# Cross-attention with folded weights: another order of the loads and of the first pairs' work

### What is the reference?

```python
def _cma(x1, x2, ...):                       # once with audio, once with video
    x1n, x2n = _ln(x1, ln1_g, ln1_b), _ln(x2, ln2_g, ln2_b)
    q, k, v = x1n @ Wq + bq, x2n @ Wk + bk, x2n @ Wv + bv
    attn = softmax(einsum('bqe,bke->bqk', q, k) * e ** -0.5)
    return einsum('bqk,bke->bqe', attn, v) @ Wo + bo

# text: (64, 128, 256); audio, video: (64, 128, 128); Wq: 256x256; Wk, Wv: 128x256; fc_W: 256x256
output = _cma(text, audio, ...) + _cma(text, video, ...) + text
return _ln(output, ln_g, ln_b) @ fc_W + fc_b + output
```

### What does the change do?

The sync engine issues Wk before x of pair 0 and Wv behind it, ahead of the contexts of pair 0, and Wo ahead of pair 1. x of pair 0 has its own semaphore, and GpSimd makes its scale and offset in a chain of five operations on two columns; a second chain does the contexts' four columns. So all later counts of chains are one higher. On VectorE, k2T stands in front of the statistics of pair 0 and the low half of M in front of those of pair 1. On ScalarE, v2T and the high half of M follow q2T directly. On TensorE, the first half of o follows M directly, the second half comes in front of u of pair 0, and the turning of pair 0's contexts goes behind that u.

```diff
@@ -167,6 +167,7 @@
         hi_made, lo_made = sem("hi_made"), sem("lo_made")
 
 
+        x_first_in, x_first_bn_done = sem("x_first_in"), sem("x_first_bn_done")
         loaded = [sem(f"loaded{s}") for s in range(X_RING)]
         stored = [sem(f"stored{s}") for s in range(2)]
         mixed_in, turned_ready = [sem(f"mixed_in{s}") for s in range(2)], sem("turned_ready")
@@ -209,6 +210,14 @@
 
             return p + 5
 
+        def chains(k):
+
+            return k + 2
+
+        def loads(p):
+
+            return 48 * (p // X_RING + 1) - (16 if p % X_RING == 0 else 0)
+
         def mixes(p):
 
             return 64 * ((p - TURNED_ON_PE) // 2 + 1)
@@ -256,7 +265,8 @@
                 wait_pairs(sp, cn_ready, p - RING + 1)
                 wait_pairs(sp, y_ready, p - X_RING + 1)
                 arrived = loaded[p % X_RING]
-                sp.dma_start(x_ring[:, p % X_RING], x_pairs[p]).then_inc(arrived, 16)
+                if p > 0:
+                    sp.dma_start(x_ring[:, p % X_RING], x_pairs[p]).then_inc(arrived, 16)
                 sp.dma_start(raw[:, p % RING, 0], c_pairs[p]).then_inc(arrived, 16)
                 sp.dma_start(raw[:, p % RING, 1], f_pairs[p]).then_inc(arrived, 16)
 
@@ -295,9 +305,10 @@
                 if TURNED_ON_PE <= t + 2 < PAIRS:
                     write_blocks(t + 2)
 
-            def load_wkv():
-                for i in range(2):
-                    sp.dma_start(wkv[:, :, i, :], w_kv[:, i].rearrange("a p e -> p a e")).then_inc(wkv_in[i], 16)
+            def load_wkv_x():
+                sp.dma_start(wkv[:, :, 0, :], w_kv[:, 0].rearrange("a p e -> p a e")).then_inc(wkv_in[0], 16)
+                sp.dma_start(x_ring[:, 0], x_pairs[0]).then_inc(x_first_in, 16)
+                sp.dma_start(wkv[:, :, 1, :], w_kv[:, 1].rearrange("a p e -> p a e")).then_inc(wkv_in[1], 16)
 
             def load_wo():
                 sp.dma_start(rows[:, :, :], bias_rows).then_inc(rows_in, 16)
@@ -306,7 +317,8 @@
             def load_wf():
                 sp.dma_start(wf[:, :, :], fc_w.rearrange("(k p) d -> p k d", p=P)).then_inc(wf_in, 16)
 
-            run_periods(period, 4, 5, before={-4: load_wkv, -3: load_wo, -2: load_wf})
+            load_wkv_x()
+            run_periods(period, 4, 5, before={-4: load_wo, -2: load_wf})
             for s in range(2):
                 sp.wait_ge(stored[s], 16 * (PAIRS // 2 + s))
 
@@ -328,7 +340,10 @@
                 w, r, cols = k % 2, k % RING, slice(first, after)
                 wait_pairs(pool, xn_ready, min(k - 3, PAIRS))
                 wait_pairs(pool, yn_ready, k - 8)
-                if first < 6:
+                n = chains(k) if after > 2 else 1
+                if after == 2:
+                    pool.wait_ge(x_first_bn_done, 1)
+                elif first < 6:
                     pool.wait_ge(in_bn_done, k + 1)
                 squares = stats[:, w].rearrange("p i b s -> p (i b) s")[:, cols, 2]
                 mean = stats[:, w].rearrange("p i b s -> p (i b) s")[:, cols, 1]
@@ -339,18 +354,18 @@
                 elif after > 6:
                     pool.wait_ge(y_bn_done, k - y_chain(0) + 1)
                 pool.tensor_tensor(var_eps[:, w, cols], squares, add, ALU.add).then_inc(var_done, 1)
-                pool.wait_ge(var_done, k + 1)
+                pool.wait_ge(var_done, n)
                 pool.tensor_tensor(power[:, w, cols], var_eps[:, w, cols], minus_half[:, cols], ALU.pow).then_inc(power_done, 1)
-                pool.wait_ge(power_done, k + 1)
+                pool.wait_ge(power_done, n)
                 pool.tensor_tensor(rstd[:, r, cols], power[:, w, cols], root, ALU.mult).then_inc(rstd_done, 1)
-                pool.wait_ge(rstd_done, k + 1)
+                pool.wait_ge(rstd_done, n)
                 pool.tensor_tensor(mean_rstd[:, w, cols], mean, rstd[:, r, cols], ALU.mult).then_inc(prod_done, 1)
-                pool.wait_ge(prod_done, k + 1)
+                pool.wait_ge(prod_done, n)
                 pool.tensor_tensor(offset[:, r, cols], one[:, cols], mean_rstd[:, w, cols], ALU.subtract).then_inc(norm_ready, 1)
 
             def normalise_c(p):
                 r = p % RING
-                pool.wait_ge(norm_ready, p + 1)
+                pool.wait_ge(norm_ready, chains(p))
                 wait_pairs(pool, ac_done, p - CN_RING + 1)
                 for a in range(2):
                     for b in range(2):
@@ -371,7 +386,9 @@
             def period(t):
                 if t in (0, 1):
                     normalise_attn(t)
-                norm_scalars(t + 3, 0 if is_pair(t + 3) else 6, 8 if is_pair(t - 2) else 6)
+                if t == -3:
+                    norm_scalars(0, 0, 2)
+                norm_scalars(t + 3, 6 if t + 3 >= PAIRS else 2 if t == -3 else 0, 8 if is_pair(t - 2) else 6)
                 if is_pair(t + 3):
                     normalise_c(t + 3)
                 if 2 <= t < PAIRS - 1:
@@ -419,6 +436,11 @@
                 act.activation(flat(f_hi), flat(f2), ACT.Copy).then_inc(hi_made, 1)
 
 
+            def make_q2T_v2T_m_hi():
+                make_q2T()
+                make_v2T()
+                make_m_hi()
+
             act.wait_ge(consts_made, 1)
             act.activation(first_exp[:, :], mean_dt[:, 0:1], ACT.Exp)
 
@@ -445,7 +467,7 @@
 
             def normalise_x(t):
                 w, r = t % 2, (t + 2) % RING
-                act.wait_ge(norm_ready, t + 2 + 1)
+                act.wait_ge(norm_ready, 1 if t == -2 else chains(t + 2))
                 wait_pairs(act, xT_done, t + 2 - 1)
                 for b in range(2):
                     last = act.activation(xn[:, w, b, :], x_ring[:, (t + 2) % X_RING, b, :], ACT.Identity,
@@ -472,7 +494,7 @@
 
             def normalise_y(t):
                 w, r = t % 2, y_chain(t - 2) % RING
-                act.wait_ge(norm_ready, y_chain(t - 2) + 1)
+                act.wait_ge(norm_ready, chains(y_chain(t - 2)))
 
                 for b in range(1 if is_last(t - 2) else 2):
                     last = act.activation(yn[:, w, b, :], y[:, (t - 2) % RING, b, :], ACT.Identity,
@@ -505,8 +527,6 @@
                     take_attnT(t, v)
                 if is_pair(t + 1):
                     xn_high(t, v)
-                if t == -1:
-                    make_m_hi()
                 if t == 1:
                     make_f_hi()
                 if t in (1, 2):
@@ -530,7 +550,7 @@
                 if is_pair(t - 2) and not t == 2:
                     normalise_y(t)
 
-            run_periods(period, 3, 2, before={-2: make_q2T, -1: make_v2T})
+            run_periods(period, 3, 2, before={-2: make_q2T_v2T_m_hi})
 
         @block.vector
         def _(dve):
@@ -630,12 +650,20 @@
                               cn[:, p % CN_RING].rearrange("p a b (j c) -> p (a b) j c", c=32)).then_inc(turned_ready, 1)
 
             def x_stats(p):
-                dve.wait_ge(loaded[p % X_RING], 48 * (p // X_RING + 1))
-                wait_pairs(dve, norm_ready, p - 1)
-                dve.bn_stats(stats[:, p % 2, 0].rearrange("p b s -> p (b s)"),
-                             x_ring[:, p % X_RING].rearrange("p b d -> p d b"))
+                if p == 0:
+                    dve.wait_ge(x_first_in, 16)
+                else:
+                    dve.wait_ge(loaded[p % X_RING], loads(p))
+                if p >= 2:
+                    dve.wait_ge(norm_ready, chains(p - 2))
+                last = dve.bn_stats(stats[:, p % 2, 0].rearrange("p b s -> p (b s)"),
+                                    x_ring[:, p % X_RING].rearrange("p b d -> p d b"))
+                if p == 0:
+                    last.then_inc(x_first_bn_done, 1)
 
             def raw_stats(p):
+                if p == 0:
+                    dve.wait_ge(loaded[0], loads(0))
                 for a in range(2):
                     last = dve.bn_stats(stats[:, p % 2, 1 + a].rearrange("p b s -> p (b s)"),
                                         raw[:, p % RING, a, :, :].rearrange("p b d -> p d b"))
@@ -667,7 +695,7 @@
 
             def y_stats(p):
                 dve.wait_ge(y_ready, p + 1)
-                wait_pairs(dve, norm_ready, y_chain(p) - 1)
+                dve.wait_ge(norm_ready, chains(y_chain(p) - 2))
                 dve.bn_stats(stats[:, y_chain(p) % 2, 3].rearrange("p b s -> p (b s)"),
                              y[:, p % RING].rearrange("p b d -> p d b")).then_inc(y_bn_done, 1)
 
@@ -708,7 +736,7 @@
                 if t == PAIRS + 1:
                     yn_low(t, v)
                     r = y_chain(t - 2) % RING
-                    dve.wait_ge(norm_ready, y_chain(t - 2) + 1)
+                    dve.wait_ge(norm_ready, chains(y_chain(t - 2)))
                     dve.tensor_scalar(yn[:, w, 1, :], y[:, (t - 2) % RING, 1, :], rstd[:, r, 7:8], offset[:, r, 7:8],
                                       ALU.mult, ALU.add).then_inc(yn_second_ready, 1)
                     add_result(t - 4)
@@ -728,8 +756,6 @@
                     dve.wait_ge(xhi_ready, t + 1 + 1)
```

(35 more changed lines are left out.)

### What did one profiled run look like?

The page is one execution under the profiler, slowest core; times in us unless marked ns, Lnnn a source line. Parts: engine busy times, 40 slices in busy tenths (PEclk is TensorE's granted clock), DMA queues, the critical chain, the costliest instruction groups (busy, mean ns, idle before and its releaser), DMA issues.

```text
span 269.4 us, 6739 instructions
## 1 busy us (share of the span) xinstructions
PE 254.9 (95%) x2134; PEld 247.4 (92%) x2134; DVE 219.1 (81%) x415; ACT 201.1 (75%) x566; POOL 173.4 (64%) x359
## 2 busy tenths in 40 slices
PE   6699968999999999999998999999999999999995
PEld 6687858999999999999997999998999999999984
DVE  3586865888898988987888889888889898776784
ACT  3567665878888888888686688776888888886841
POOL 1589597667776677677666576776677667732340
PEclk9999997999999999999999999999999999999999
DMA  6972443245664555555544555566646555432104
GB/s 174 331 214 87 143 153 117 91 155 186 197 195 139 163 174 160 186 186 175 183 119 140 184 188 180 186 197 194 184 126 192 183 175 192 168 106 93 43 0 156
DMA packets 58501, 43.19 MB, mean 160 GB/s; under 512 B 4705, under 2 KB 54625, under 8 KB 58466
## 3 DMA queue, kind: packets, MB, share of 16 engines
q1 hardware_dynamic: 58466, 42.77, 51.1%
HBM read 26.49 MB, written 16.25 MB: 159 GB/s over the span
## 4 chain that ended last, share of the span: by engine, by line
PE 50%; DMA 16%; POOL 12%; SPq 11%; issue 5%; DVE 4%; ACT 1%; POOLq 0%; DVEq 0%; ACTq 0%
DMA scratch<-turned 10%; PE bank_s L896 7%; PE bank_ac L936 6%; POOL cn L358 5%; SPq L275 5%; POOL power L343 4%; PE bank_y L971 4%; DMA raw<-in_fside 4%; PE bank_y L966 3%; PE bank_y L967 3%; PE bank_u L951 3%; PE bank_f L878 3%; PE bank_u L956 3%; PE bank_f L865 3%; PE bank_u L952 3%
## 5 line engine op out<-in xcount | busy, mean ns | idle before, releaser
L366 POOL TENSOR_TENSOR attn<-exps,inv_sum 128x512 f32<-128x512 f32 x31 | 32.3, 1040 | 44.7 <-DVE inv_sum L618 44.7
L358 POOL TENSOR_SCALAR cn<-raw,rstd,offset 128x128 f32<-128x128 f32 x128 | 56.0, 452 | 3.3
L343 POOL TENSOR_TENSOR power<-var_eps,minus_half 128x8 f32<-128x8 f32 (+2 forms) x37 | 54.3, 1466 | 2.9
L464 ACT ACTIVATE exps<-bank_s,neg_max 128x128 f32<-128x128 f32 x128 | 45.0, 370 | 1.0 <-DVE neg_max L602 1.0
L429 ACT ACTIVATE yT_hi<-bank_ac 128x512 fp32r<-128x512 f32 x28 | 16.7, 597 | 33.9 <-PE bank_ac L848 33.9
L451 ACT ACTIVATE xn<-x_ring,offset,rstd 128x256 f32<-128x256 f32 x64 | 35.1, 606 | 4.6 <-POOL offset L349 4.6
L478 ACT ACTIVATE yn<-y,offset,rstd 128x256 f32<-128x256 f32 x63 | 35.1, 621 | 3.9 <-POOL offset L349 3.9
L951 PE MATMUL bank_u<-xT_hi,m_hi 128*128 128x256 f32 x128 | 35.9, 303 | 0.0
L936 PE MATMUL bank_ac<-attnT,cn 128*128 128x128 f32 x256 | 34.6, 279 | 0.4 <-ACT attnT L439 0.4
L896 PE MATMUL bank_s<-mixed,uT 128*128 128x128 f32 x240 | 33.0, 282 | 0.9 <-DMA mixed<-scratch 0.9
L952 PE MATMUL bank_u<-xT_hi,m_lo 128*128 128x256 f32 x128 | 33.1, 280 | 0.0
(11 more groups left out here) (154 smaller groups left out, 687.5 us busy)
## 6 DMA issues: line engine op xcount, KB each, us to landing
x_ring<-in_x SPq DMA_DIRECT2D x32, 256.0 KB, 2.8
out<-result SPq DMA_DIRECT2D x31, 256.0 KB, 3.2
scratch<-turned SPq DMA_DIRECT2D x30, 256.0 KB, 3.3
mixed<-scratch SPq DMA_DIRECT2D x120, 64.0 KB, 2.0
raw<-in_ctx SPq DMA_DIRECT2D x32, 128.0 KB, 2.8
raw<-in_fside SPq DMA_DIRECT2D x32, 128.0 KB, 3.1
wq<-in_Wq SPq DMA_DIRECT2D x2, 256.0 KB, 2.9
wkv<-in_Wkv SPq DMA_DIRECT2D x2, 256.0 KB, 5.1
```

The lines of the kernel that those rows point to most:

```text
L343: pool.tensor_tensor(power[:, w, cols], var_eps[:, w, cols], minus_half[:, cols], ALU.pow).then_inc(power_done, 1)
L358: last = pool.tensor_scalar(cn[:, p % CN_RING, a, b, :], raw[:, r, a, b, :], rstd[:, r, i:i + 1], offset[:, r, i:i + 1], ALU.mult, ALU.add)
L464: last = act.activation(exps[:, w, i, :], bank_s[:, i * P:(i + 1) * P], ACT.Exp, bias=neg_max[:, w, i:i + 1], accum_out=exp_sum[:, w, i:i ...
```

### What were the times without the change?

| | before |
|---|---|
| median of three runs | 271.03 us (269.79 to 271.39) |
| the profiled execution | 271.17 us, span 269.4 us |
| PE busy | 254.9 us (95%) |
| DVE busy | 219.1 us (81%) |
| ACT busy | 201.1 us (75%) |
| POOL busy | 173.4 us (64%) |
| HBM read, written | 26.49 MB, 16.25 MB |

### What was expected?

GpSimd was taken to bound the fill; its extra 1.6 us of chain would mostly vanish in its 2.62 us wait and TensorE's freed 1.7 us, leaving 0.2 us: 271.0 + 0.2 = 271.2 us, range 269.2 to 273.4 us.

### Did it help?

The kernel now needs 0.78% more time.

| | before | after |
|---|---|---|
| median, 22 runs each | 271.21 us | 272.86 us |
| ratio, 95% interval | | 1.0078 (1.0051 to 1.0105) |
| the profiled execution | 271.17 us, span 269.4 us | 272.10 us, span 270.3 us |
| PE, POOL busy | 254.9, 173.4 us | 254.8, 175.4 us |

The changed kernel is slower by 0.8%, 1.65 us between the medians. The two profiled executions differ by 0.9 us only.

The account below looks back on a forecast made before the run.

Parts of the forecast that it names:

- GpSimd bounds the fill: Start of the kernel: the chain of waits stays on GpSimd, with one break, from 9.21 us until pair 2's weights at 41.2 us.
- A chain costs 1.9 us on two columns and 2.2 us on four: GpSimd, scalars of pair 0: two chains instead of one combined chain of 2.5 us, together 1.6 us more.
- No head start: VectorE ahead of GpSimd's first chain: k2T ends near 8.6 us, statistics of x near 9.3, so the chain starts no earlier.
- The wait for pair 1's inverse sums: GpSimd from 27.71 us: its 2.62 us of standing gives room for the 1.6 us delay, leaving 0.2 us.
- The credit: TensorE from 22.23 us, ahead of turning pair 0's weights: the second half of o, some 1.7 us, is gone there.
- the gap moves along: GpSimd's wait shifts with late weights: whole 1.6 us, plus 0.8 us for late Wk, reach the end; over 1% slower 0.12.

### Why the time held its range and the loss was larger than forecast

The main cause: the change put k2T (the turned Wk with its bias) in front of the statistics of the first x on VectorE, and so hung GpSimd's first chain of scalars on TensorE's turn of Wk. With k2T put behind those statistics, and everything else of the change kept, the kernel took 269.73 us, ratio to the kernel before 0.9995 (0.9956 to 1.0035), where the change as made has 1.0078 (1.0051 to 1.0105), each against the kernel before run beside it. So mended, the change costs nothing, and gains nothing either. A pair's weights are its exponentials times their inverse sums; TensorE takes over behind those of pair 2. The first chain's start and those weights' start are from one profile each. The third row's program is the changed kernel up to 17.4 us, where spare transposes fill TensorE's idle time:

| kernel | first chain starts, us | weights of pair 2, us | median, us (kernel before beside it) |
|---|---|---|---|
| before | 9.21 | 40.21 | 271.21 |
| changed, two profiles | 9.56 and 9.90 | 40.93 and 41.30 | 272.86 (271.21) and 273.12 (271.20) |
| changed, TensorE filled | 10.43 | 41.72 | 273.48 (271.20) |
| before with the split chain alone | 8.03 | 40.49 | 270.05 (271.20) |
| changed, k2T behind the statistics | 8.39 | 40.59 | 269.73 (270.19) |

The forecast was 0.2 us slower, and 1.65 us was measured: the sign was right and the size was not. The time stayed in the range because its upper end allowed for the whole delay and more.

Point by point:

- *GpSimd bounds the fill.* Right: in the changed kernel too the chain of waits stayed on it from 9.56 us to 41.9 us, with one break. With GpSimd alone delayed by 2.3 us, the kernel before went from 270.19 to 274.11 us. But its lead is short: with k2T behind the statistics the chain lies on TensorE's folding and what follows from it until 23.57 us.
- *A chain costs 1.9 us on two columns and 2.2 us on four, 1.6 us more than the one of 2.5 us.* Nearly right: 1.8 us from 9.56 to 11.37, and 2.1 us from there to 13.48, so 1.4 us more.
- *No head start: statistics of x end near 9.3 us.* Right for the profiled execution (9.41 us), and taken too lightly. It was read as a fixed time. k2T waits for TensorE, whose start varies: four matmuls from Wq took 0.61 us in one execution and 1.07 in another, and the first chain started anywhere from 9.56 to 10.43 us. In the kernel before it waits for loads alone.
- *The wait for pair 1's inverse sums takes up most of the delay, 0.2 us is left.* This is the step that failed, in size. The 0.2 us was set and not added up, as 1.6 less 1.7 leaves nothing. The weights of pair 0 came 1.96 us later, not 1.6. GpSimd's wait ahead of pair 1's weights is no room by itself: with GpSimd alone delayed in the kernel before, it was still 2.68 us, for 2.67. The credit is what TensorE no longer does ahead of the turn, the second half of o. That was put at its own 1.7 us of TensorE time, but what counts is how long the finished weights had stood waiting for TensorE to turn them. Before, they were done at 23.04 and turned at 24.41 us, a wait of 1.37; after, done at 25.01 and turned at 25.10, a wait of 0.09. The credit was the difference, 1.28 us, so 1.96 - 1.28 = 0.68 us was left, and the weights of pair 1 indeed started 0.69 us later (31.06 for 30.37), those of pair 2 0.72 us later.

```profile
24.41 0.60 PE L827 MATMUL bank_pT<-ident,attn 128*128 128x128 f32 x4
```

```profile
25.10 0.62 PE L849 MATMUL bank_pT<-ident,attn 128*128 128x128 f32 x4
```

  The first fence is the kernel before, the second the changed one; each start is to be held against the end of the weights that it turns.

- *Slower if the gap moves along and the whole delay reaches the end, and k2T comes late besides: 273.4 us.* The gap didn't move along: GpSimd's wait shrank to 1.4 us in all three profiles with the change's order. The late k2T did come about, in the execution where TensorE was slow at the start (0.87 us later), and in the two later starts the weights of pair 2 were 1.1 and 1.5 us late.

So the profiles show a fill that ends 0.7 to 1.5 us later than in the kernel before, and 0.3 to 1.1 us later than with k2T behind the statistics. That k2T's place makes the loss is shown by the times; that all 1.65 us of it goes by way of GpSimd is not. TensorE's granted clock differs between these profiles too, where TensorE takes over from GpSimd and has just stood idle (2.2 us ahead of 39.6 us and 1.1 us ahead of 41.3 us in the kernel before, and nearly so in the others). The rows are the busy time and granted clock from 40 to 48 us (columns: PE, PEld, DVE, ACT, POOL busy, PEclk, DMA share, GB/s) of the kernel before, the changed kernel, the changed one with spare transposes, and the one with k2T behind the statistics:

```profile
40.00:48.00 8.00, 6.94 (x47) 6.73 (x46) 4.25 (x8) 4.95 (x15) 5.35 (x11) 0.79 0.32 98
40.00:48.00 8.00, 6.67 (x43) 6.44 (x44) 3.52 (x6) 4.92 (x14) 6.10 (x13) 0.79 0.43 128
40.00:48.00 8.00, 6.26 (x29) 5.87 (x30) 3.04 (x5) 4.25 (x8) 6.87 (x14) 0.57 0.53 162
40.00:48.00 8.00, 6.94 (x60) 6.70 (x61) 5.20 (x10) 6.45 (x18) 6.33 (x13) 1.00 0.38 104
```

The first two have one stretch at 0.50 there, the level of 1.2 GHz; in the third it lasts from 41.2 to 48.0 us; the fourth has none, and its span is 2.3 us shorter than that of the kernel before. Two other kernels show a stretch earlier: with the two chains merged again, and with GpSimd delayed in the kernel before, x of pair 0 was late, TensorE idled 2.0 and 2.7 us, and the granted clock fell to 0.50 for about 3 us, with half of o taking 1.9 us instead of 1.0. The profile with the merged chains has two stretches and a mean clock of 0.987, the kernel before and the changed one have one stretch and 0.994. Of all the runs whose clock was read, 18 of the changed kernel's 28 are near 0.987, and 15 of 40 of the kernel before. No profile caught the changed kernel itself with more than one stretch, so that the clock makes up the rest of the loss is argued, not shown.

What doesn't explain the loss: the second chain itself (it stands in the kernel of 269.73 us too; with the chains merged again and all else changed, the kernel took 273.56 us; with the chain split in the kernel before, 270.05, both against 271.20), and TensorE's idle time near 18 us (filled with spare transposes, 273.48 us).

### What carries over to other kernels?

An operation that waits for another engine must not stand in an in-order queue ahead of one whose data has landed, when the latter heads the longest chain: 1.1 us of k2T in front of 0.7 us of statistics, with the wait ahead of k2T, cost this kernel 0.8%. To value work taken off an engine, measure how long the next item really waited there, not how long the work took. A wait on an engine takes up a delay only if what it waits for doesn't come later with that delay. And where a start depends on an engine that comes to speed at varying times, take several profiles before calling it a time.

### What did the runs show of the hardware?

- TensorE ran its first real matmuls at about half their later rate, and for how long differs by execution: groups of four of 128x129 took 1.07, then 0.61 us, the step coming near 5 us in five of the eight profiles and at 7 us or later in three, while the granted clock in the profile's windows read 1.00 all through. The Trainium skill, page "TensorE: Matmul & The Clock Gate", part 1, "The HAM clock gate", says that the default state is throttled, that activity releases it, and that the number of slow matmuls at a kernel's start varies from run to run. These durations agree; the granted clock doesn't show it.
- On GpSimd the power took 0.71, 1.01, 1.33 and 1.64 us on 2, 4, 6 and 8 columns, while an addition or product mostly took 0.20 us on any of them. Splitting that chain therefore costs less than a whole second one: 3.9 us for two against 2.5 us for one.
- GpSimd delayed by 2.3 us made the kernel 3.9 us longer. In the one profile, of its longest run, TensorE stood idle for 2.66 us and then worked at a granted clock of 0.50; the mean clock of its six runs was 0.980 to 0.987, against 0.987 to 1.000 in the kernel before beside it.
